# First loads and folds in another sequence with unread products ahead, softmax of two 16-head attentions in halves, another interleaving

**Trace summary.** The page is one execution under the profiler, slowest core; times in us unless marked ns, Lnnn a source line. Parts: engine busy times, 40 slices in busy tenths (PEclk is TensorE's granted clock), DMA queues, the critical chain, the costliest instruction groups (busy, mean ns, idle before and its releaser), DMA issues.

```text
span 2569.6 us, 41556 instructions
## 1 busy us (share of the span) xinstructions
PE 2361.3 (92%) x16402; PEld 1573.6 (61%) x16402; DVE 1462.5 (57%) x3879; ACT 1168.8 (45%) x2930; POOL 920.2 (36%) x852
## 2 busy tenths in 40 slices
PE   7999989989999998899999899899899999889988
PEld 5665656556656565565666565566565666556655
DVE  5446565655455656655644656655565565666453
ACT  4544335445445434444543453344455345344543
POOL 4414253433233335233322433443332243535210
PEclk9999999999999999999999999999999999999999
DMA  5000000000000000000000000000000000000000
GB/s 226 1 1 1 1 9 9 9 1 17 1 1 9 1 1 9 9 9 9 9 1 3 7 1 1 9 9 9 9 5 1 5 1 1 1 1 1 1 1 9
DMA packets 6098, 26.54 MB, mean 10 GB/s; under 512 B 656, under 2 KB 656, under 8 KB 5136
## 3 DMA queue, kind: packets, MB, share of 16 engines
q1 hardware_dynamic: 5904, 23.89, 2.5%
HBM read 21.79 MB, written 2.10 MB: 9 GB/s over the span
## 4 chain that ended last, share of the span: by engine, by line
PE 70%; DVE 18%; ACT 6%; issue 4%; POOL 3%; DMA 0%; POOLq 0%; DVEq 0%; SPq 0%; ACTq 0%
PE ps L461 9%; PE ps L478 7%; PE ps L516 6%; PE ps L492 5%; PE ps L843 4%; PE ps L582 3%; PE ps L561 3%; PE ps L484 3%; PE ps L559 3%; PE ps L556 3%; PE ps L446 3%; PE ps L604 2%; PE ps L800 2%; PE ps L790 2%; ACT P L1078 2%
## 5 line engine op out<-in xcount | busy, mean ns | idle before, releaser
L1830 POOL TENSOR_TENSOR P<-P,small 128x384 f32<-128x384 f32 x384 | 315.6, 844 | 585.5 <-DVE small L1359 585.3
L1078 ACT ACTIVATE P<-ps,small 128x192 f32<-128x192 f32 x768 | 313.5, 420 | 202.3 <-DVE small L1351 201.5
L1803 POOL TENSOR_TENSOR small<-small,mhalf 128x4 f32<-128x4 f32 x112 | 128.4, 1147 | 592.9 <-DVE small L1339 313.2
L478 PE MATMUL ps<-kvT,big 128*128 128x192 f32 x1536 | 308.1, 339 | 29.1 <-ACT P L1078 23.8
L478 PEld LDWEIGHTS ps<-kvT,big 128*128 128x128 f32 x1536 | 248.0, 193 | 73.0 <-ACT P L1078 54.1
L1351 DVE TENSOR_REDUCE small<-ps 128x2 f32<-128x384 f32 x384 | 210.3, 552 | 141.0 <-PE ps L478 134.4
L461 PEld LDWEIGHTS ps<-wts,P 128*128 128x128 f32 x1920 | 231.8, 191 | 52.7 <-issue 37.8
L461 PE MATMUL ps<-wts,P 128*128 128x128 f32 x1920 | 249.7, 279 | 4.1 <-DVE P L1746 2.8
L1920 POOL TENSOR_TENSOR P<-T 128x512 f32<-128x512 f32 x96 | 123.4, 1285 | 216.0 <-ACT T L1221 146.3
L492 PE MATMUL ps<-value,big 128*128 128x128 f32 x1536 | 189.6, 277 | 2.0 <-DVE big L1391 2.0
L492 PEld LDWEIGHTS ps<-value,big 128*128 128x128 f32 x1536 | 180.3, 192 | 10.3 <-issue 7.0
(11 more groups left out here) (277 smaller groups left out, 4475.5 us busy)
## 6 DMA issues: line engine op xcount, KB each, us to landing
ctok<-ctok_dram SPq DMA_DIRECT2D x8, 512.0 KB, 3.5
ctxT<-ctx_dram SPq DMA_DIRECT2D x8, 512.0 KB, 3.5
big<-fold_dram SPq DMA_DIRECT2D x3, 1024.0 KB, 9.9
wts<-weights_dram SPq DMA_DIRECT2D x1, 2530.0 KB, 25.6
wts<-weights_dram SPq DMA_DIRECT2D x1, 2189.0 KB, 19.1
X<-x_dram SPq DMA_DIRECT2D x8, 256.0 KB, 3.0
out_dram<-X SPq DMA_DIRECT2D x8, 256.0 KB, 2.0
wts<-weights_dram SPq DMA_DIRECT2D x1, 1536.0 KB, 28.8
```

Source lines behind the costliest of these rows:

```text
L478: m = pe.matmul(ps[s][:, at:at + KEYS], big[s][:, BANK * b + 128 * p:BANK * b + 128 * p + 128], kvT[s][:, keys_at(b):keys_at(b) + KEYS], s ...
L1078: m = act.activation(probs(s, b // 2)[:, to:to + KEYS], ps[s][:, at:at + KEYS], ACT.Exp, bias=small[s][:, 4 * e + p:4 * e + p + 1], accum_ ...
L1803: pool.tensor_tensor(rstd(s, name, n), variance(s, name, n), mhalf[:, 0:n], ALU.pow).then_inc(*sig("rstd", s))
L1830: m = pool.tensor_tensor(view, view, over(small[s][:, at:at + 2], 2, [128, 2, KEYS]), ALU.mult)
```

**Old kernel.**

| | before |
|---|---|
| median of 3 runs | 2569.65 us (2569.62 to 2570.13) |
| profiled execution, own time | 2571.44 us |
| span of the profiled execution | 2569.6 us |
| mean granted TensorE clock | 0.984 |
| TensorE busy | 2361.3 us, 92% |
| VectorE busy | 1462.5 us, 57% |
| ScalarE busy | 1168.8 us, 45% |
| GpSimd busy | 920.2 us, 36% |
| chain that ended last | PE 70%, DVE 18%, ACT 6%, issue 4%, POOL 3% |

**Reference program.**

```python
x = x + L0_xattn(ctx, ln(x), ...)   # 16 heads of 64; Wq, Wk and Wv, Wout are folded per head
x = x + L0_attn(ln(x), W_hg, W_out) # gated recurrence, "rnn"
...
x = x + L1_ffn(ln(x), ...)          # causal attention, 16 heads of 8 ("m1"), then experts
x = x + L2_xattn(ctx, ln(x), ...)
x = x + L2_attn(ln(x), ...)         # windows of 64, 16 heads of 8 ("loc")
...
scores = einsum('bhqd,bhkd->bhqk', q, k) / sqrt(8)
attn = softmax(scores)              # over 64 keys; causal mask in "m1"
out = einsum('bhqk,bhkd->bhqd', attn, v)
```

**Modification.** The first loads are split and put in another sequence: half of the query and key weights (heads 0 to 7), constants, the short columns, the context, then the other half. TensorE issues ten products of ones that nobody reads before it waits for the first weights. The fold of the query bias moves behind the first transposes, and half of the copies of the folded weights move from ScalarE to VectorE. Maxima, subtraction and exponentials of `m1` and `loc` are done in halves of eight heads. Two semaphores of the recurrence become one counter; GpSimd writes the ones. All bit strings for the interleaving but that of SyncE are new.

```diff
+WARM = 10
 ORDER = dict(
-    pe=(2471, ...
+    pe=(2472, ...
-    act=(1675, ...
+    act=(1740, ...
-    dve=(1972, ...
+    dve=(2038, ...
...
-                sp.dma_start(big[0][:, 0:2048], fold[:, 0:2048]).then_inc(w_fold_qk, 16)
-                sp.dma_start(col[:, :], cols[:, :]).then_inc(w_cst, 16)
+                for at in (0, 1024):
+                    sp.dma_start(big[0][:, at:at + 512], fold[:, at:at + 512]).then_inc(w_fold_a, 16)
                 sp.dma_start(cst[:, :], consts[:, :]).then_inc(w_cst, 16)
+                sp.dma_start(col[:, 0:rows_at], cols[:, 0:rows_at]).then_inc(w_cst, 16)
                 load_context(0)
+                for at in (512, 1536):
+                    sp.dma_start(big[0][:, at:at + 512], fold[:, at:at + 512]).then_inc(w_fold_b, 16)
+                for at in (0, 2048):
+                    sp.dma_start(big[1][:, at:at + 2048], fold[:, at + 2048:at + 4096]).then_inc(w_fold, 16)
...
                         turn(s, 0, N0[s])
+                        if i == 0 and s == 0:
+                            yield
+                            query_bias()
...
+                pe.wait_ge(prep, 1)
+                for k in range(WARM):
+                    pe.matmul(bank(1, 3), ones_b[:, :], over(ones_b[:, :], 1, [128, 4, 128]), start=True, stop=True)
                 for j in range(H0 // 2):
+                    if j == 0:
+                        pe.wait_ge(w_fold_a, 32)
+                    if j == 4:
+                        pe.wait_ge(w_fold_b, 32)
                     for hh in range(2):
                         at = 128 * block_of(2 * j + hh, H0)
                         m = pe.matmul(ps[0][:, at:at + 128], rows(0, "q0T", j, hh), rows(0, "k0T", j, hh), start=True, stop=True)
...
                     def exps(t):
-                        yield
-                        act.wait_ge(*on("n_sub", s, i, u0 + t))
-                        act.activation(sco(s, t), sco(s, t), ACT.Exp, scale=HD ** -0.5).then_inc(*sig("n_exp", s))
+                        for hf in range(2):
+                            yield
+                            act.wait_ge(*on("n_sub", s, i, HALVES[name] + 2 * t + hf))
+                            half = sco(s, t)[:, 512 * hf:512 * hf + 512]
+                            act.activation(half, half, ACT.Exp, scale=HD ** -0.5).then_inc(*sig("n_exp", s))
...
                     def minus_max(t):
-                        yield
-                        dve.wait_ge(*on("n_s", s, i, u0 + t))
-                        sc = bank(s, 0, 2).rearrange("p (h k) -> p h k", k=SEQ)
-                        link(dve.tensor_reduce(small[s][:, 0:16], sc, AX.X, ALU.max))
-                        dve.tensor_tensor(sco(s, t).rearrange("p (h k) -> p h k", k=SEQ), sc,
-                                          over(small[s][:, 0:16], 2, [128, NH, SEQ]), ALU.subtract).then_inc(*sig("n_sub", s))
+                        for hf in range(2):
+                            yield
+                            dve.wait_ge(*on("n_s", s, i, u0 + t))
+                            sc, top = bank(s, hf).rearrange("p (h k) -> p h k", k=SEQ), small[s][:, 8 * hf:8 * hf + 8]
+                            link(dve.tensor_reduce(top, sc, AX.X, ALU.max))
+                            dve.tensor_tensor(sco(s, t)[:, 512 * hf:512 * hf + 512].rearrange("p (h k) -> p h k", k=SEQ), sc,
+                                              over(top, 2, [128, 8, SEQ]), ALU.subtract).then_inc(*sig("n_sub", s))
```

More of the change, by code:

```diff
@@ L39 @@
 FOLD = [("q0T", 1024), ("k0T", 1024), ("v0T", 1024), ("o0", 1024), ("q2T", 512), ("k2T", 512), ("v2T", 512), ("o2", 512)]
-COLUMNS = [("lmw", 1), ("lmb", 1), ("llw", 1), ("llb", 1), ("bout0", 128), ("bq0", 8), ("bv0", 8),
+COLUMNS = [("lmw", 1), ("lmb", 1), ("llw", 1), ("llb", 1), ("bq0", 8), ("bv0", 8),
            ("bq1", 1), ("bk1", 1), ("g1", 1), ("g2", 1), ("gm", 1), ("bm", 1), ("gl", 1), ("bl", 1),
            ("bqkv", 3), ("moe2_b1", 8), ("conv_w", 8), ("conv_b", 2), ("moe3_b1", 8),
-           ("br", 8), ("bg", 8),
+           ("br", 8), ("bg", 8), ("bout0", 128),
            ("lmw_row", 128), ("lmb_row", 128), ("llw_row", 128), ("llb_row", 128),
@@ L84 @@
[L84 to L95, removed]
+    pe=(2472, int(""
+        "4880610e044020a700401004020064ff8efaf567a8218ceb4dbdc6f16455ab07414148840af5c5cca04649c271c9d539dc76"
+        "5c6f18b5cea44000e9bfd1fc6efe8de826020fd73b500408c2087ffff1d0522060082105c94ff1dfcf575fffac10f19ae958"
+        "d1bfe9fe95fbeed303a240a4502bee8ed401c184c7878754e6e5a6b3b962d739000018bad7f8ffbfef7141400085c00a19c6"
+        "ba25957fffe7414881c20803c81367c77ebab7fdff3045876ba5630eebddfabfd7db4c0e89029140ad975f3007223650ce1d"
+        "539f71c783e58b5ce4000062eb77e3edffa3f68211010fcb201dd0518afffef1d0e86900401005a04d9f17eeeaddfffd679b"
+        "fc20aecdbc4dc667bb5fd9c1d280522812fbdf514818a7c1e3aa1dffff80ffef5dc69bfbe7bfeff21a2d9f87394819d1f8ed"
+        "fe4d1ca09c27ffff", 16)),
@@ new lines @@
+    act=(1740, int(""
+        "480205448864c09000440127f59f5e9feed9da5c40a930f00901c0010212da2e7eb735470e8cdac398767f853bff850b8fbc"
+        "f320082422fee0991640001bb8ce7ddfffa7fa943dafb71e77d24c3c0241c00802543c4e7ebd66468d1cdb200f1ecd7c7fff"
+        "a8130524a0533ca92bdfe0991680006e70ce7bbfffc7fa9436d7c9fafed24c3c0241c004088cd8667eb73d43611cdb200f1e"
+        "cdc3fffeb10b158e710734452df9cfb40000201e70ce7bbfffd3ff7ddd430f0deee8b0f00902c2100a9e5ab9a1f7ff9ff1f9"
+        "b1fb5775f78eab9779d6f407d73c01fff", 16)),
@@ new lines @@
+    dve=(2038, int(""
+        "a1ce3280890331601008018ee3e61ec48ee63170f5133eb1f0827036fc5b14343746478861e19834f7d8f993c43c81c87a8f"
+        "bdbd8e3b6f60bff73cce19001a4632ec40310a80441bf00025bb79efbe447b0826679bff1df27f48c9ec7ba163437b13c0a2"
+        "78a18c4f7d8fc278c3c81c41e897f2ee6ff7f905f51800341e3768e77ec403138441113e00022eddff7764531c826a66fcbb"
+        "9fcff48c9ec7ac9a5436567c23074c62c0f7d8f993c43c819863897f3bccef2ff07fd8643883762329b5bd954440111003e0"
+        "0012edddefbe6f6c60cdf276c8e4f3f34f03cfe2a2d93e73b7042c319c1e6d19fffe7e3e56de77f8effce61c5ffffe4000ec"
+        "fffd", 16)),
@@ L96 @@
     pool=(610, int(""
-        "65799246303cc3b8615827c03aabff86be07c115187e06eccc5f113300f2b508ffbee36cc7c8c3807e06e330ff49985c0f90"
-        "3657ff8b9947a01c2a7e07d8c0ff14cc11cce836bbbffefe8f", 16)),
+        "66b5205b303c17531421c1b5255fdde6bc47c82b807e07b8c0ff4994215339253fdb71fe07c04f816e07d8c0ff498c21333a"
+        "259fde71f8c7c09b84ce07d94c6f53184b0cd49ffde67fef0f", 16)),
     sp=(26, int(""
@@ L111, in weave @@
     assert all(next(s, count) == count for s in parts)
-ONCE = ["rnn_gate", "rnn_in", "rnn_tanh", "rnn_keep0", "rnn_keep1", "rnn_h", "lora_z_ps", "lora_z", "lora_zs",
+ONCE = ["rnn_tanh", "rnn_keep0", "rnn_keep1", "rnn_h", "lora_z_ps", "lora_z", "lora_zs",
         "h0_x",
@@ L130 @@
 BIASED = ["h0", "lora", "x1", "loc"]
-PROJ = ["lin", "lin.v", "m1", "m1.p1", "m1.v", "loc", "loc.v"]
+PROJ = ["rnn.g", "rnn.i", "lin", "lin.v", "m1", "m1.p1", "m1.v", "loc", "loc.v"]
 MANY = {"kv": KV, "var": VARS, "rstd": VARS, "tok": TOKENS, "zT_ps": TURNS, "zT": COPIES, "y_ps": SUMS, "x_biased": BIASED,
@@ L136 @@
         "n_q": ["lin", "loc"], "n_k": ["lin", "loc"], "v_sb": ["lin", "m1", "loc"],
-        "bd_ready": 9, "bd_dve": ["lin", "m1", "loc"], "n_s": 12, "n_sub": 12, "n_exp": 8, "n_pT": 16, "n_pT_sb": 16,
+        "bd_ready": 9, "bd_dve": ["lin", "m1", "loc"], "n_s": 12, "n_sub": 20, "n_exp": 16, "n_pT": 16, "n_pT_sb": 16,
         "n_o": 12, "n_y": 12, "m1_ps": 2 * MOE1_K, "m1_t": 2 * MOE1_K, "m1_ab": MOE1_K, "m1_g": MOE1_K,
@@ L337, in build @@
         X1_SCALE = float(D) ** -0.5
-        w_fold_qk, w_fold = sem("w_fold_qk"), sem("w_fold")
+        w_fold_a, w_fold_b, w_fold = sem("w_fold_a"), sem("w_fold_b"), sem("w_fold")
         w_cst, w_main = sem("w_cst"), sem("w_main")
@@ L384, in build @@
         GROUP = dict(lin=0, m1=1, loc=2)
+        HALVES = dict(m1=4, loc=12)
         with nc.Block() as block:
@@ L499, in heads @@
                             pe.wait_ge(fold_act, 4)
+                            pe.wait_ge(fold_dve, 2)
                         if r == 0 and g != 1:
@@ L609, in next_scores @@
                         yield
-                        pe.wait_ge(*on("n_sub", s, i, u0 + t - 1))
+                        pe.wait_ge(*on("n_sub", s, i, HALVES[name] + 2 * t - 1))
                         pe.wait_ge(*on("bd_ready", s, i, 3 * GROUP[name] + t - 1))
@@ L624, in softmax_heads @@
                             yield
[L625 to L629, removed]
+                            pe.wait_ge(*on("n_exp", s, i, 2 * v0 + 2 * t + hf))
+                            if hf == 0 and t == 0:
+                                pe.wait_ge(*on("v_sb", s, i, name))
+                            elif hf and t:
                                 pe.wait_ge(*on("n_y", s, i, u0 + t - 1))
@@ L662, in rnn @@
                     turn(s, 0, N[s])
-                    for name, ks, beat in (("rnn_gate", (2, 3), "rnn.g"), ("rnn_in", (0, 1), "rnn.i")):
```

(84 more changed lines are left out.)

14 lines of the change are left out of this document (3 added, 11 removed).

**Effect.** The edit saved 1.1% of the run time.

| | before | after |
|---|---|---|
| median | 2569.64 us (2567.67 to 2570.13, 4 runs) | 2540.55 us (2537.39 to 2542.19, 4 runs) |
| ratio of the times | | 0.9887, 95% interval 0.987 to 0.9904 |
| profiled execution, own time | 2571.44 us | 2539.96 us |
| span | 2569.6 us | 2538.2 us |
| TensorE busy | 2361.3 us | 2355.5 us |

The account below looks back on a forecast made before the run. The prediction took TensorE, busy for 92% of the span, to bound the kernel. From 2569.65 us it took off 8 for the start and 5 for the halves, with 0 for the interleaving: 2556 us, range 2540 to 2567.

Parts of the forecast that it names:

- The start gives 8 us.: Kernel start: unread products lift TensorE to full rate, weights split, bias products moved; 8 us saved, passing through to the end.
- The added instructions fall on engines with idle time and cost nothing directly.: Softmax halves: their extra instructions land on engines with 43% and 55% idle time, at no direct cost.
- I take 5 us back: Softmax in halves: the first half's subtraction and exponential are ready sooner, so TensorE waits less before transposes; 5 us saved.
- The interleaving I can't cost from rows; I take it as 0.: New instruction sequence of the two slots: taken as 0, with some 8 us either way.
- The way to the other side: VectorE: one slot's critical norms behind the other's halves add more waits than the start saves; 2578 us, slower given 0.10.

**Why the prediction was wrong in size and in both its causes.**

**The measured outcome and its main cause.** The change gained 29.1 us (2569.64 to 2540.55). It comes from the new interleaving of the two slots, and from halves that let the other slot's work in between. With the new interleaving alone the kernel took 2553.42 us where the kernel before took 2570.51 beside it: 17.1 us gained. With the halves added to it, and the start still that of before, it took 2533.99 us: 19.4 us more. With the start added it took 2540.55 us: about 6.6 us given back. In idle time of TensorE these steps are 208.3, 198.0, 183.9 and 182.7 us. That the forecast had the direction right is mostly luck: one of its two gains was a loss, the other wasn't where it was looked for, and most of the gain lay in the term put at nothing and in what the halves do together with it.

**"The start gives 8 us."** This step failed. The forecast took it that ten unread products bring TensorE to full rate for all that follows. The reading of the half rate was right, but the forecast didn't ask whether TensorE would go on working. It named the queue before the second half of the weights, and put no price on it. The load was split in two, and the second half was queued behind 332 KB of constants, the short columns and 512 KB of context; it landed at 9.98 us, where before the whole 1 MB had landed at 7.08. TensorE did 1.18 us of work between 5 and 10 us, and the granted clock was 0.50 between 15 and 20 us. With 16 more unread products in that wait the clock stayed up, and the bias took 1.95 us in place of 3.53. The time still stayed at 2539.17 us. The next limit in that kernel was the norms of the context, which stand behind the copies of the folded weights on VectorE: the first of them began at 10.76 us before the change, at 12.21 us after it and at 13.14 us with the 16 products, which themselves held the second fold up for 0.87 us after its weights had landed. So the second fault was to sum TensorE durations without asking what the next wait would be. The Trainium skill, "TensorE: Matmul & The Clock Gate", Part 1, says that "the default state is throttled, and activity releases the throttle". The trace agrees: with TensorE nearly idle between 5 and 10 us the granted clock fell from 1.00 to 0.56 and then 0.50.

**"The added instructions fall on engines with idle time and cost nothing directly."** Wrong. With the halves alone, side by side in the old interleaving, the kernel took 2580.24 us, 9.7 us more. Two halves keep VectorE for 2.73 us where a whole tile took 2.47, and the next scores wait for both: TensorE's waits for the subtraction, ahead of scores and mask, rose from 8.8 to 15.2 us. A low busy share doesn't mean that an engine is off the path at the moment in question. The cost is no fixed one: in the new interleaving halves side by side took 2556.44 us and whole tiles 2555.19, the same within the spread.

**"I take 5 us back" for the halves.** Wrong in mechanism and in size. The forecast looked for the gain in the tile's own chain, at transposes that could start sooner, and read 9.7 us of idle TensorE there. Of these 8.3 were weight loads, which wait beside the products; the products themselves idled 1.4 us, so that 5 us were not to be had there. In the new interleaving the halves brought 19.4 us without the start and 14.6 with it. What they bring hangs on the other slot: VectorE is free for it after 1.4 us (680 and 691 ns) and not after 2.4 (1215 and 1224 ns), and TensorE's wait for the exponentials of the cross attentions fell from 16.4 to 10.9 us. The tile's own chain gave something too, but behind the transposes: the wait for copies of the transposed probabilities fell from 6.5 to 2.0 us. With the halves put side by side again, and all else as in the changed kernel, it took 2556.44 us; with that done on VectorE alone, 2558.75 us. So 16 to 18 us hang on 19 of 64 tiles in which VectorE does other work, most of it maxima of the other slot's cross attentions, between the halves. In the second of these kernels TensorE lost most of it as busy time at a lower granted clock (2371.4 us at 0.982, after 2355.5 at 0.989) and not as idle time.

**"The interleaving I can't cost from rows; I take it as 0."** This was the largest miss: 17 us alone. It could not be costed from the rows of before, but they showed that there was something to take: waits of 40.1 us for a norm, with one of 6.6 us, and 23.8 us for exponentials of the cross attentions, in an engine that takes its instructions in a fixed sequence. With the interleaving alone these were 30.7 and 16.4 us, and the waits for the subtraction 2.0 in place of 8.8. A further 7.8 us were TensorE's busy time, with the same products at a mean granted clock of 0.991 in place of 0.984. Which of the new places make the gain wasn't tried.

**The way to the other side** (norms of one slot behind halves of the other on VectorE, in the new interleaving) didn't come about: waits for norms fell there. Halves on VectorE did cost time in the old interleaving, 9.7 us, but mostly through the subtraction (6.4 us more of waits) and less through norms (40.1 to 42.5 us).

**What stays open.** The cost of the start is 6.6 us with the halves and 1.8 us without them. The unread products themselves take 3.7 us, in a wait. The kernel with the start is 2.0 us behind the one without it at 94 us and 6.0 us at 2415 us; the later part wasn't followed, nor was the start tried alone in the old interleaving. TensorE's busy time varies with its stretches at half rate: with the halves together on both engines it was 2357.0 us and idle 196.9, with them together on VectorE alone 2371.4 and 188.2. How much of a gain is a wait saved and how much a clock kept up is therefore not one figure.

**What to carry to other kernels.**

Where two independent streams share engines in a fixed sequence, look at how long one item holds an engine against the other stream: here splitting it paid where the sequence put the other stream's work in between (14.6 and 19.4 us). Side by side the halves brought nothing in one sequence (2556.44 against 2555.19 us) and cost 9.7 us in the other. Judge a split and its sequence together, and try each alone. When a view gives idle time before a line, ask whether it is the products or the weight loads beside them that idled: here 8.3 of 9.7 us were the latter. Unread products against the half rate brought nothing here, where TensorE had to wait again before the real work; bringing the data in time first wasn't tried.

**What the runs showed of the hardware.**

- The fixed part of a VectorE reduction from PSUM, an estimate from 1215 ns for 1024 columns and 680 for 512, is 145 ns, with 1.04 ns for a column; of the subtraction 160 ns (1224 and 692), and of ScalarE's exponential 201 ns (1057 and 629). As neighbouring instructions overlap a little, two VectorE halves took 2.73 us from start to end where the whole took 2.47, 0.26 us more and not 0.305.
- A short wait can be paid twice. After 2.09 us in which TensorE's products stood still for one exponential, the granted clock was 0.72 in the next 6 us, and four products took 2.93 us in place of 1.72; at the same place of the changed kernel the wait was 0.95 us and the granted clock stayed at 1.00. The interleaving alone took 7.8 us off TensorE's busy time with not one product fewer.
- In the kernel before the rows give a granted clock of 1.00 from 0 to 20 us, while two products of the same form took 3.75 us there and 1.81 later (5.42 for six). At the very start of this trace the durations are the surer sign.
